# Grouped attention: where the value products stand among the transposes of a step

## The chip, the cores and the metric

One Trainium2 chip, eight cores, one launch. Every core computes half of the queries of one batch element (4 batch elements, 2 halves); the cores do not talk to each other. The time is device microseconds of the slowest core. TensorE is fed by one queue in program order; ScalarE, VectorE and GpSimd have a queue each; the engines meet through semaphores only.

## The reference

Four attention layers follow one another. What is computed, cut to its shape:

```python
x = L0(x, ctx)   # grouped attention: 32 query heads of 8 features, 8 key/value heads, 256 keys; output projection, residual, layer norm
x = L1(x, ctx)   # two cross attentions, 16 heads of 128 features, one learned key and value each; then an MLP of 1024
x = L2(x, ctx)   # one head of 256 features
x = L3(ctx, x)   # latents: 16 heads of 16 features, keys from ctx and x (512), masked; output projection, RMS norm, MLP

scores = einsum('bkgld,bksd->bkgls', q, k) * scale + mask
attn   = softmax(scores, axis=-1)
out    = einsum('bkgls,bksd->bkgld', attn, v)      # "value products" below
```

## The kernel before

The layers are stages one after another: the grouped attention (about 11 to 75 us of the span), a norm, two wide attentions (matmuls from 82 to 259 us), an MLP (from 264 us), the single head (from 281 us), the latent attention (297 to 332 us) and a last MLP. Layers L0 and L3 share one function, `small_head_attention` (L222): tiles of the first are named `gqa_`, of the second `latent_`. The change is inside this function, so it works at both places.

The function walks in steps. A step n takes four or two heads at once: `J` heads (4 in the grouped layer, 2 in the latent one) of 256 or 512 keys, which together give 1024 score columns for 128 queries. Four steps are a block: the 128 output features of one half of the heads, for one tile of 128 queries. The grouped layer has 16 steps in 4 blocks, the latent layer 8 steps in 2 blocks; after the last step the loop runs on for some empty steps, called the drain here. Per step, each engine's queue holds the following.

- TensorE (L423 to L465): the scores of step n + 2 (`score`, L401, matmul L413) into one of two score buffers; they wait for `maxed` of step n. Then the transposes of step n (L437), eight of 128 x 128 in two halves of four, each half into its own bank of `psT`. The first half waits for `exped` of step n and for `pt_first` of step n - 1, the second for `pt_second` of step n - 1: these say that the bank has been copied out. Between and behind the halves stand the value products (L452) of the block before: for each of two key tiles `t`, four matmuls with 32 output rows each, which sit side by side in the array (`tile_position`). Each of the four is two records in the trace. A block has eight such `t`, two in each of its four steps s = 0 to 3. At s = 0 they wait for both copies of the last step of their block. At the end of step s = 1 the reciprocals of the sums are transposed (L463), at s = 2 spread over the heads (L466).
- VectorE (L569 to L608): adds the mask to the scores of step n and takes the maximum (L585), then copies the transposes of step n - 2 out of `psT` (L596): both halves where n is even, the second alone where ScalarE has the first. At s = 1 come the reciprocals (L602) and the product with them (L607).
- ScalarE (L508 to L530): the exponentials of step n (L512), at s = 2 and 3 the small copies L518 and L523, and then the copy of the first half of step n - 1 (L529), at odd steps in the grouped layer and at even ones in the latent layer.
- `psT` is there once: each half of a step's transposes can only run when the same half of the step before has been copied. `PT`, which takes the copies and feeds the value products, is there twice, by block.

Steps 0 to 3 have no value products, since no block is behind them; the projections that feed the scores (`make`, L360) run among these steps instead. Loads and the weight preparation on GpSimd (L795, L1450) run beside the grouped stage and wait for nothing of it.

Of the kernel before, what the change touches and what calls it, by code (L numbers as in the profile page):

```python
# [19 lines left out]
P = 128  # L20
# [201 lines left out]
def small_head_attention(k, name, J, QT, queryT, keyTs, attnT, wq, wk, wv, bq, bk, bv_row, sel, mask_of,  # L222
# [17 lines left out]
    nc = k.nc  # L240
    NK = len(keyTs) * S
    ST = NK // P
    G = 4
# [3 lines left out]
    NB = KC * QT  # L247
    STEPS = 4 * NB
    TAIL = 6
    SM = 3  # L250
    PV = J * ST
# [6 lines left out]
    psC = k.ps(f"{name}_psC", [P, 2, BANK])  # L258
# [5 lines left out]
    Vpad = early.Vpad if early is not None else k.sb(f"{name}_Vpad", [P, ST, KC * G, J, 32])  # L264
    Sm = k.sb(f"{name}_Sm", [P, SM, 2 * BANK])
    PT = k.sb(f"{name}_PT", [P, 2, G, PV, P])
# [15 lines left out]
    pt_first = k.sem(f"{name}_pt_first")  # L282
    pt_second = k.sem(f"{name}_pt_second")
# [4 lines left out]
    R_ready = k.sem(f"{name}_R_ready")  # L288
    pv_done = k.sem(f"{name}_pv_done")
# [3 lines left out]
    S2, S3, T0, T1, C0, C1 = range(6)  # L293
# [3 lines left out]
    if SHARED:  # L297
        JOBS = [("k", 0, 0, T0, "dve", -2), ("q", 0, 0, T1, "dve", -2), ("ks", 0, 0, C0, "dve", -2),
                ("qs", 0, 0, C1, "both", -2), ("ks", 0, 1, S2, "dve", -2), ("qs", 0, 1, S3, "both", -2),
                ("q", 1, 0, T0, "dve", -2), ("v", 0, 0, T1, "dve", -2), ("ks", 1, 0, C0, "act", -1),  # L300
                ("qs", 1, 0, C1, "both", -1), ("ks", 1, 1, C0, "act", 0), ("qs", 1, 1, C1, "both", 0)]
    else:
        JOBS = [("k", 0, 0, T0, "dve", -2), ("q", 0, 0, T1, "dve", -2), ("ks", 0, 0, C0, "dve", -2),
                ("qs", 0, 0, C1, "both", -2), ("ks", 0, 1, S2, "act", -2), ("ks", 0, 2, S3, "dve", -2),
                ("k", 1, 0, T0, "dve", -2), ("q", 1, 0, T1, "dve", -2), ("ks", 0, 3, C0, "act", -1),
                ("qs", 1, 0, C1, "both", -1), ("ks", 1, 0, C0, "act", 0), ("ks", 1, 1, C1, "act", 0),
                ("v", 1, 0, C0, "dve", 1), ("ks", 1, 2, C1, "act", 1), ("ks", 1, 3, C1, "act", 2)]
# [4 lines left out]
    def wait_loaded(eng, what):  # L312

        for load in loads.get(what, []):
            eng.wait_ge(*load)

    def jobs_at(n):
        return [job for job in JOBS if job[5] == n]
# [11 lines left out]
    def wait_freed(eng, job):  # L330

        for taker in TAKERS[job[4]]:
            mine = [x for x in JOBS if taker in TAKERS[x[4]]]
            eng.wait_ge(freed[taker], mine.index(job) + 1)

    def named(kind, c, i):
        return next(job for job in JOBS if job[:3] == (kind, c, i))
# [13 lines left out]
    def steps():  # L351
        for n in range(STEPS + TAIL):
            yield n, n % 4, n // 4 - 1, n // 4 - 2

    with nc.Block() as block:
# [3 lines left out]
        def _(pe):  # L359
# [41 lines left out]
            def score(n):  # L401
                c, qt = block_of(n)
                g = n % 4
                if n == 1:
                    for b in (S2, S3):
                        wait_freed(pe, [x for x in JOBS if x[3] == b][-1])
                if n >= 2:
                    pe.wait_ge(maxed, n - 1)
                if qt == 0:
                    wait_freed(pe, named("ks", c, g // KB))  # L410
                    wait_freed(pe, named("qs", c, g // QB))
                for j, columns in heads(n):
                    ins = nc.tensor.matmul(psS[:, n % 2, columns], Qz[:, j, G * c + g, qt * P:(qt + 1) * P],  # L413
                                           Kst[:, G * c + g, :], start=True, stop=True)
                ins.then_inc(scored, 1)
# [7 lines left out]
            for n, s, u, _ in steps():  # L423
                if n + 2 < STEPS:
                    score(n + 2)
                for half in range(2):
                    if n < STEPS:
                        if n == 0 and half == 0:
                            wait_loaded(pe, "turn")
                            for b in (T0, T1):  # L430
                                wait_freed(pe, [x for x in JOBS if x[3] == b][-1])
                        if half == 0:
                            pe.wait_ge(exped, n + 1)
                        if n >= 1:
                            pe.wait_ge(pt_second if half else pt_first, n)
                        for t in range(4 * half, 4 * half + 4):
                            ins = nc.tensor.transpose(psT[:, t * P:(t + 1) * P], Sm[:, n % SM, t * P:(t + 1) * P],  # L437
                                                      ident)
                        ins.then_inc(turned, 1)
                    if 0 <= u < NB:  # L440
                        if s == 0 and half == 0:
                            pe.wait_ge(pt_first, 4 * u + 4)
                            pe.wait_ge(pt_second, 4 * u + 4)
                            if u == 0:
                                wait_freed(pe, named("v", len(keyTs) - 1, 0))
                                for b in (C0, C1):
                                    wait_freed(pe, [x for x in JOBS if x[3] == b][-1])
                            else:
                                pe.wait_ge(R_ready, u)
                        c, t = u // QT, 2 * s + half  # L450
                        for g in range(G):
                            ins = nc.tensor.matmul(psC[32 * g:32 * g + 32, u % 2, 0:P],  # L452
                                                   Vpad[:, t % ST, G * c + g, t // ST, :], PT[:, u % 2, g, t, :],
                                                   start=(t == 0), stop=(t == PV - 1), tile_position=(0, 32 * g))
                        if t == PV - 1:
                            ins.then_inc(pv_done, 1)
                for job in jobs_at(n):
                    make(job)
                if 0 <= u < NB and s == 1:
                    pe.wait_ge(rec_ready, u + 1)  # L460
                    if u >= 1:
                        pe.wait_ge(out_ready, u)
                    nc.tensor.transpose(psC[0:G * J, (u + 1) % 2, P:2 * P], rec[:, :], ident).then_inc(rec_turned, 1)  # L463
                if 0 <= u < NB and s == 2:
                    pe.wait_ge(recT_ready, u + 1)  # L465
                    nc.tensor.matmul(psC[:, (u + 1) % 2, 2 * P:3 * P], expand, recT[:, :], start=True, stop=True  # L466
                                     ).then_inc(rec_spread, 1)
# [65 lines left out]
        def _(dve):  # L533
            def take(job):
                kind, c, i, b, _, _ = job
                if kind in "kq":

# [1201 lines left out]
```

## Time and profile before

| | |
|---|---|
| median of 3 runs | 351.86 us (350.17 to 385.75) |
| profiled execution | 352.3 us, span 350.4 us on the slowest core |
| span of the cores | 344.0 to 350.4 us |
| TensorE busy | 298.1 us (85%), weight loads 257.7 us (74%) |
| VectorE busy | 212.8 us (61%) |
| ScalarE busy | 186.8 us (53%) |
| GpSimd busy | 124.8 us (36%) |

Busy time is the time in which an engine had an instruction running. The transposes L437 of the grouped stage are 21.5 us of TensorE's 298.1, with 6.5 us of idle time ahead of them, the exponentials L512 31.7 us of ScalarE's, the maxima L585 23.1 us of VectorE's. The windows of time named below are us from the start of the span; PE is TensorE's matmuls and PEld its weight loads.

### The profile page before, as it was taken

Reading aid. Unit: us, or ns where it says so; the run is one execution under the profiler, and the core shown is the slowest. Engines: PE = TensorE matmul, PEld = TensorE weight load, DVE = VectorE, ACT = ScalarE, POOL = GpSimd, SP = SyncE. Lnnn points to the kernel's source line nnn. Section 1 sums busy time; section 2 is a strip of 40 time slices with the busy share of each in tenths; the row PEclk is TensorE's granted clock in tenths of the full one; section 3 lists DMA queues with packets and bytes.
Section 4 is the critical chain, followed back from the end, with each engine's and each line's share of the span. In section 5 each row is a group of like instructions: output and inputs, shape, how many; then the busy total and the mean of one; then the engine's idle time right before and its main releaser. Section 6 shows DMA issues by size and latency. Waiting matters only on the chain. (4 is left out here: it accounts for less than half of the span.)

```text
span 350.4 us, 6283 instructions; the slowest of 8 cores (344.0 to 350.4 us)
## 1 busy us (share of the span) xinstructions
PE 298.1 (85%) x2208; PEld 257.7 (74%) x2208; DVE 212.8 (61%) x561; ACT 186.8 (53%) x512; POOL 124.8 (36%) x165
## 2 busy tenths in 40 slices
PE   2385999876889999999888999999988987888756
PEld 1284866544879999999677999999977765675445
DVE  4399888737478667676437766667731033778320
ACT  2049988815366555665524656656544241487242
POOL 9208422005373665658207566553400021000000
PEclk9998799995899999999969999999999999999978
DMA  7998840005269599657405725720110000600000
GB/s 195 261 347 309 234 156 4 1 2 182 67 177 308 194 306 345 206 166 242 139 2 156 262 95 176 245 62 0 54 67 2 0 1 0 242 0 2 0 2 15
DMA packets 10800, 45.77 MB, mean 131 GB/s; under 512 B 1169, under 2 KB 2065, under 8 KB 9362
## 3 DMA queue, kind: packets, MB, share of 16 engines
q1 hardware_dynamic: 7746, 30.09, 26.5%
q0 software_dynamic: 2592, 14.68, 13.0%
q10 hardware_dynamic: 432, 0.61, 0.7%
q8 instruction: 18, 0.29, 0.4%
q14 instruction: 12, 0.10, 0.1%
HBM read 45.24 MB, written 0.13 MB: 129 GB/s over the span
## 5 line engine op out<-in xcount | busy, mean ns | idle before, releaser
L1077 ACT ACTIVATE wide_psS<-wide_psS,wide_nmax 128x257 f32<-128x257 f32 x64 | 28.4, 444 | 50.4 <-DVE wide_nmax L1133 50.4
L795 POOL TENSOR_TENSOR wide_qkv<-wide_qkv_full,wide_qkv 128x768 fp32r<-128x768 f32 x22 | 40.0, 1841 | 16.7 <-DMA wide_qkv_full<-in_qkv 14.8
L900 POOL TENSOR_TENSOR wide_v<-wide_v_full,wide_v 128x512 fp32r<-128x512 f32 x16 | 20.5, 1280 | 54.5 <-ACT wide_v L1071 54.5
L512 ACT ACTIVATE gqa_Sm<-gqa_Sm,gqa_nmax 128x256 f32<-128x256 f32 x64 | 31.7, 498 | 3.5 <-DVE gqa_nmax L585 3.4
L989 PE MATMUL wide_psS<-wide_qk 128*128 128x258 f32 x192 | 31.0, 295 | 0.4 <-DVE wide_Pr L1143 0.4
L1012 PE MATMUL wide_psC<-wide_PT,wide_v 128*128 128x256 f32 x192 | 30.8, 296 | 0.0
L1116 DVE SCALAR_TENSOR_TENSOR wide_qk<-wide_psQ,cols,wide_qk 128x512 fp32r<-128x512 f32 x32 | 23.9, 745 | 11.1 <-ACT wide_qk L1064 11.1
L1022 PE MATMUL wide_psO<-wide_wo,wide_ctxT 128*128 128x256 f32 x128 | 30.3, 379 | 0.0
L1133 DVE TENSOR_REDUCE wide_nmax<-wide_psS 128x1 f32<-128x257 f32 x64 | 24.3, 418 | 8.0 <-PE wide_psS L989 8.0
L1064 ACT ACTIVATE wide_qk<-wide_psQ,cols 128x512 fp32r<-128x512 f32 x32 | 22.0, 688 | 13.0 <-PE wide_psQ L952 12.4
L1143 DVE TENSOR_SCALAR wide_Pr<-wide_psS,wide_rec 128x256 f32<-128x256 f32 x64 | 28.0, 480 | 1.1
L989 PEld LDWEIGHTS wide_psS<-wide_qk 128*128 128x128 f32 x192 | 26.3, 190 | 1.4 <-DVE wide_Pr L1143 0.8
L437 PE MATMUL gqa_psT<-consts,gqa_Sm 128*128 128x128 f32 x128 | 21.5, 300 | 6.5 <-ACT gqa_PT L529 3.1
L952 PE MATMUL wide_psQ<-cT_high,wide_qkv 128*128 128x256 f32 x88 | 18.9, 296 | 7.9 <-POOL cT_low L1233 4.6
L1012 PEld LDWEIGHTS wide_psC<-wide_PT,wide_v 128*128 128x128 f32 x192 | 25.0, 189 | 0.1
L1022 PEld LDWEIGHTS wide_psO<-wide_wo,wide_ctxT 128*128 128x128 f32 x128 | 23.0, 190 | 2.6
L585 DVE CUSTOM_DVE_ANT_0 gqa_Sm<-gqa_psS,mask 128x256 f32<-128x256 f32 x64 | 23.1, 418 | 2.1 <-PE gqa_psS L413 2.1
L1148 DVE TENSOR_TENSOR wide_PT<-wide_psT,wide_PT 128x512 fp32r<-128x512 f32 x32 | 21.8, 681 | 2.9 <-ACT wide_PT L1085 2.9
L437 PEld LDWEIGHTS gqa_psT<-consts,gqa_Sm 128*128 128x128 f32 x128 | 15.2, 151 | 10.4 <-issue 6.6
L952 PEld LDWEIGHTS wide_psQ<-cT_high,wide_qkv 128*128 128x128 f32 x88 | 13.8, 194 | 9.8 <-POOL cT_low L1233 5.0
L1085 ACT CAST wide_PT<-wide_psT 128x512 fp32r<-128x512 f32 x32 | 18.6, 582 | 3.3 <-PE wide_psT L1000 3.3
L1138 DVE RECIPROCAL wide_rec<-wide_sums 128x2 f32<-128x2 f32 x32 | 5.3, 166 | 23.9 <-ACT wide_psS L1077 23.9
(242 smaller groups left out, 721.7 us busy)
## 6 DMA issues: line engine op xcount, KB each, us to landing
wide_qkv_full<-in_qkv SPq DMA_DIRECT2D x16, 768.0 KB, 5.8
wide_qkv<-in_qkv POOLq DMA_DIRECT2D x11, 768.0 KB, 6.4
wide_wo<-in_wo SPq DMA_DIRECT2D x16, 256.0 KB, 4.5
wide_qkv_last<-in_qkv POOLq DMA_DIRECT2D x5, 768.0 KB, 4.8
value_rows<-in_bv SPq DMA_DIRECT2D x2, 1024.0 KB, 16.1
learned_value_rows<-in_bias_v SPq DMA_DIRECT2D x2, 1024.0 KB, 19.0
mlp_w<-in_w_fc SPq DMA_DIRECT2D x2, 1024.0 KB, 12.6
mlp_w<-in_mlp_w SPq DMA_DIRECT2D x2, 1024.0 KB, 6.6
```

The costliest lines, as they stand in the source:

```text
L437: ins = nc.tensor.transpose(psT[:, t * P:(t + 1) * P], Sm[:, n % SM, t * P:(t + 1) * P], ident)
L512: ins = nc.scalar.activation(Sm[:, n % SM, columns], Sm[:, n % SM, columns], ACT.Exp, bias=nmax[:, n % SM, j:j + 1], scale=-1.0, accum_out ...
L585: ins = nc.vector.tensor_tensor_reduce(Sm[:, n % SM, columns], psS[:, n % 2, columns], mask_of(block_of(n)[1]), -1.0, 3.4e38, ALU.add, ALU ...
L795: pool.tensor_tensor(self.qkv[g % self.QKV_RING][:, 1, piece], self.qkv_full[:, g % 2, piece], self.qkv[g % self.QKV_RING][:, 0, piece].bi ...
L952: ins = nc.tensor.matmul(psQ[:, kind * S:(kind + 1) * S], w.qkv[g % w.QKV_RING][:, x, o:o + P], src[y][:, c, :], start=(x, y, c) == (0, 0, 0),
L989: ins = nc.tensor.matmul(psS[:, n % RING, 0:KW], qk[:, h % QK, x, qt * P:(qt + 1) * P], qk[:, h % QK, y, S:S + KW], start=(x, y) == (0, 0) ...
L1012: ins = nc.tensor.matmul(psC[:, 0:S], v[:, h // 2 % 2, x, st, o:o + P], PT[:, h % 2, y, st, :], start=(x, y, st) == (0, 0, 0), stop=(x, y, ...
L1022: ins = nc.tensor.matmul(psO[:, t * D:(t + 1) * D], ctxT[:, (2 * p + c) % CTX, t * P:(t + 1) * P], w.wo[:, g % w.WO_RING, c, :], start=Fal ...
L1077: nc.scalar.activation(psS[:, n % RING, 0:KS], psS[:, n % RING, 0:KS], ACT.Exp, bias=nmax[:, n % 4:n % 4 + 1], accum_out=sums[:, h % 2, qt ...
L1116: nc.vector.scalar_tensor_tensor(out=qk[:, h % QK, 1, 0:2 * S], in0=psQ[:, :], scalar=bq[:, h:h + 1], in1=qk[:, h % QK, 0, 0:2 * S].bitcas ...
L1133: nc.vector.tensor_reduce(nmax[:, n % 4:n % 4 + 1], psS[:, n % RING, 0:KS], AXX, ALU.max, negate=True).then_inc(s.maxed, 1)
L1143: nc.vector.tensor_scalar(Pr[:, h % 2, qt, :], psS[:, (2 * h + qt) % RING, 0:S], rec[:, h % 2, qt:qt + 1], None, ALU.mult).then_inc(s.norm ...
```

## The change

On TensorE's queue the eight value-product matmuls of a step are taken out from between and behind the halves of the transposes, and stand together behind the scores of step n + 2 and ahead of the first half. Their waits (`pt_first` and `pt_second` of the block's last step, `R_ready`, at u = 0 the buffers' releases) move with them and now also stand ahead of the first half of the transposes. The two halves of the transposes keep their waits and follow each other directly. Nothing is added or removed, and no other engine's queue changes.

```diff
--- before.py
+++ after.py
@@ -423,8 +423,26 @@
             for n, s, u, _ in steps():
                 if n + 2 < STEPS:
                     score(n + 2)
-                for half in range(2):
-                    if n < STEPS:
+                if 0 <= u < NB:
+                    if s == 0:
+                        pe.wait_ge(pt_first, 4 * u + 4)
+                        pe.wait_ge(pt_second, 4 * u + 4)
+                        if u == 0:
+                            wait_freed(pe, named("v", len(keyTs) - 1, 0))
+                            for b in (C0, C1):
+                                wait_freed(pe, [x for x in JOBS if x[3] == b][-1])
+                        else:
+                            pe.wait_ge(R_ready, u)
+                    c = u // QT
+                    for t in (2 * s, 2 * s + 1):
+                        for g in range(G):
+                            ins = nc.tensor.matmul(psC[32 * g:32 * g + 32, u % 2, 0:P],
+                                                   Vpad[:, t % ST, G * c + g, t // ST, :], PT[:, u % 2, g, t, :],
+                                                   start=(t == 0), stop=(t == PV - 1), tile_position=(0, 32 * g))
+                    if s == 3:
+                        ins.then_inc(pv_done, 1)
+                if n < STEPS:
+                    for half in range(2):
                         if n == 0 and half == 0:
                             wait_loaded(pe, "turn")
                             for b in (T0, T1):
@@ -437,23 +455,6 @@
                             ins = nc.tensor.transpose(psT[:, t * P:(t + 1) * P], Sm[:, n % SM, t * P:(t + 1) * P],
                                                       ident)
                         ins.then_inc(turned, 1)
-                    if 0 <= u < NB:
-                        if s == 0 and half == 0:
-                            pe.wait_ge(pt_first, 4 * u + 4)
-                            pe.wait_ge(pt_second, 4 * u + 4)
-                            if u == 0:
-                                wait_freed(pe, named("v", len(keyTs) - 1, 0))
-                                for b in (C0, C1):
-                                    wait_freed(pe, [x for x in JOBS if x[3] == b][-1])
-                            else:
-                                pe.wait_ge(R_ready, u)
-                        c, t = u // QT, 2 * s + half
-                        for g in range(G):
-                            ins = nc.tensor.matmul(psC[32 * g:32 * g + 32, u % 2, 0:P],
-                                                   Vpad[:, t % ST, G * c + g, t // ST, :], PT[:, u % 2, g, t, :],
-                                                   start=(t == 0), stop=(t == PV - 1), tile_position=(0, 32 * g))
-                        if t == PV - 1:
-                            ins.then_inc(pv_done, 1)
                 for job in jobs_at(n):
                     make(job)
                 if 0 <= u < NB and s == 1:
```

## Rows read from the trace of the kernel before

**Rows 1.** Busy time by stretch: from:to, length, then busy us (instructions) per engine, clock.
```profile
31.90:39.50 7.60, 6.31 (x31) 5.93 (x32) 6.43 (x27) 7.54 (x28) 5.72 (x2) 0.55 0.83 265
...
44.60:55.31 10.71, 10.27 (x119) 7.02 (x115) 9.73 (x41) 9.37 (x36) 4.59 (x1) 1.00 0.30 98
...
66.02:71.99 5.97, 4.51 (x56) 2.72 (x53) 2.75 (x6) 3.56 (x12) 0.00 (x0) 1.00 0.00 0
...
318.00:328.50 10.50, 8.79 (x101) 5.37 (x101) 7.17 (x19) 5.44 (x16) 0.00 (x0) 1.00 0.01 2
```

**Rows 2.** Weight loads in order of time, grouped stage, one step: start, us, instruction, idle before.
```profile
48.07 0.53 PEld L413 LDWEIGHTS gqa_psS<-gqa_Kst,gqa_Qz 128*128 128x128 f32 x4
...
49.17 0.16 PEld L452 LDWEIGHTS gqa_psC<-gqa_PT,gqa_Vpad 128*32 128x32 f32 x8 [0.17 <-issue]
49.52 0.42 PEld L437 LDWEIGHTS gqa_psT<-consts,gqa_Sm 128*128 128x128 f32 x4 [0.20 <-issue]
50.11 0.16 PEld L452 LDWEIGHTS gqa_psC<-gqa_PT,gqa_Vpad 128*32 128x32 f32 x8 [0.17 <-issue]
50.47 0.53 PEld L413 LDWEIGHTS gqa_psS<-gqa_Kst,gqa_Qz 128*128 128x128 f32 x4 [0.20 <-DVE gqa_nmax L585]
```

**Rows 3.** Weight loads of the drain, grouped stage.
```profile
73.20 0.38 PEld L452 LDWEIGHTS gqa_psC<-gqa_PT,gqa_Vpad 128*32 128x32 f32 x16
```

**Rows 4.** Matmuls in order of time, latent stage, early step.
```profile
306.78 1.06 PE L437 MATMUL latent_psT<-consts,latent_Sm 128*128 128x128 f32 x8 [0.72 <-ACT latent_Sm L512]
307.60 1.17 PE L391 MATMUL latent_psC<-latent_kparts,l_sel 128*128 128x512 f32 x4
```

**Rows 5.** Matmuls in order of time, grouped stage.
```profile
40.64 0.43 PE L452 MATMUL gqa_psC<-gqa_PT,gqa_Vpad 128*32 128x128 f32 x8
...
44.61 0.28 PE L463 MATMUL gqa_psC<-consts,gqa_rec 128*16 128x128 f32 x1
...
45.80 0.63 PE L437 MATMUL gqa_psT<-consts,gqa_Sm 128*128 128x128 f32 x4 [0.44 <-ACT gqa_PT L529]
...
66.02 0.28 PE L463 MATMUL gqa_psC<-consts,gqa_rec 128*16 128x128 f32 x1
67.21 0.63 PE L437 MATMUL gqa_psT<-consts,gqa_Sm 128*128 128x128 f32 x4 [0.91 <-ACT gqa_PT L529]
...
71.99 1.08 PE L452 MATMUL gqa_psC<-gqa_PT,gqa_Vpad 128*32 128x128 f32 x32 [0.54 <-issue]
```

**Rows 6.** VectorE in order of time, grouped stage.
```profile
48.84 0.42 DVE L585 CUSTOM_DVE_ANT_0 gqa_Sm<-gqa_psS,mask 128x256 f32<-128x256 f32 x1 [0.74 <-PE gqa_psS L413]
...
50.22 0.69 DVE L596 COPY gqa_PT<-gqa_psT 128x512 f32<-128x512 f32 x1
...
51.24 0.42 DVE L585 CUSTOM_DVE_ANT_0 gqa_Sm<-gqa_psS,mask 128x256 f32<-128x256 f32 x1
...
52.62 1.28 DVE L596 COPY gqa_PT<-gqa_psT 128x512 f32<-128x512 f32 x2
53.82 0.41 DVE L585 CUSTOM_DVE_ANT_0 gqa_Sm<-gqa_psS,mask 128x256 f32<-128x256 f32 x1
```

**Rows 7.** ScalarE in order of time, grouped stage.
```profile
44.92 0.26 ACT L518 COPY gqa_recT<-gqa_psC 16x128 f32<-16x128 f32 x1 [0.80 <-PE gqa_psC L463]
...
48.17 0.27 ACT L523 COPY gqa_R<-gqa_psC 128x128 f32<-128x128 f32 x1 [0.54 <-PE gqa_psC L466]
```

**Rows 8.** GpSimd in order of time, after the grouped stage.
```profile
80.43 1.59 POOL L1233 TENSOR_TENSOR cT_low<-cT,cT_high 128x256 fp32r<-128x256 f32 x2 [25.79 <-ACT cT_high L1228]
```

**Rows 9.** Matmuls in order of time, latent stage, steps 4, 7 and drain.
```profile
318.19 0.63 PE L437 MATMUL latent_psT<-consts,latent_Sm 128*128 128x128 f32 x4 [0.80 <-DVE latent_PT L596]
...
326.14 0.63 PE L437 MATMUL latent_psT<-consts,latent_Sm 128*128 128x128 f32 x4 [0.94 <-ACT latent_PT L529]
...
328.54 1.08 PE L452 MATMUL latent_psC<-latent_PT,latent_Vpad 128*32 128x128 f32 x32 [0.47 <-issue]
```

**Rows 10.** Weight loads of one whole set of transposes, before step 4.
```profile
37.87 1.66 PEld L437 LDWEIGHTS gqa_psT<-consts,gqa_Sm 128*128 128x128 f32 x8
```

## The prediction

> **What bounds the kernel now.** I read the busy time by stretch first, then the queues of TensorE, VectorE and ScalarE in order of time through one block of the grouped stage, then the drain and the latent stage.
>
> The change touches only steps that carry value products: 4 to 15 of the grouped stage, 4 to 7 of the latent one. In them TensorE is the fullest engine: of one block of 10.71 us it is busy 10.27, VectorE 9.73, ScalarE 9.37, and the clock is at its upper level of 2.4 GHz [rows 1]. Nobody else is idle for long, so what TensorE gives back can only pay until the next engine is full. GpSimd and the loads wait for nothing here; GpSimd's first work after the stage waits for ScalarE's cast of the new context [rows 8], so an earlier end is handed on whole, twice: every later stage starts from the end of the one before it.
>
> Where does TensorE's step go? From scores to scores 2.40 us (48.07 to 50.47). The loads show a hole each time the queue changes between full-width matmuls and the 32-column value products: 0.17 us going in, 0.20 us coming out, and a step does it twice [rows 2]. Its own waits are few: 0.44 us in a block, ahead of the transposes of the step after the reciprocals' (L463), where ScalarE's copy is late, and 0.91 us at the same place in the last block [rows 5]. That copy is late because ScalarE stood 0.80 us for L463, which TensorE issues only when it is through with the step, and later 0.54 us for L466; VectorE stood 0.74 us for scores [rows 6, 7]. All three are waits for TensorE.
>
> **The change, term by term.**
>
> *Switches.* Two pairs of switches a step become one: 0.17 + 0.20 = 0.37 us less. Against it, eight loads take 0.16 us each time, sixteen in one lump 0.38 us [rows 2, 3], so 0.38 - 0.32 = 0.06 us more. Net 0.31 us a step: 2.40 becomes 2.09. That the two halves of the transposes lose nothing by being joined is seen where they already stand joined: eight in 0.82 us (306.78 to 307.60) [rows 4], against 0.42 twice [rows 2]. Over a block TensorE's work falls from 10.27 to 10.27 - 4 x 0.31 = 9.03 us.
>
> *The new bound of a block.* VectorE then has more to do than TensorE. Its block: four sets of maxima at 1.38 us (48.84 to 50.22), two single copies with, once, reciprocals and product behind it: 50.22 to 51.24 is 1.02 us for the three, and 0.61 us for the other copy (an estimate: half of a double one, as 52.62 to 53.82 is 1.20); two double copies at 1.20 [rows 6]. That makes 5.52 + 1.02 + 0.61 + 2.40 = 9.55 us. ScalarE's 9.37 us [rows 1] lies beside it. So a whole block takes at least 9.55 us, and at most some 10.4, if only the 0.31 us of one step arrive. I take 9.65: TensorE keeps about 0.6 us of slack for the waits that remain, and the wait of 0.44 us is now covered by the lump, which stands between the scores and the transposes, needs none of the new copies and takes 0.17 + 0.38 + 0.20 = 0.75 us. Two whole blocks lie between the L463 at 44.61 and that at 66.02 [rows 5]: 2 x (10.71 - 9.65) = 2.1 us.
>
> *The first block* has only two steps up to its L463 (40.0 to 44.61). Its lump waits for VectorE's copy as before, for the first products run at 40.64 in either order [rows 5], so the first transposes now stand behind it and come later; two steps of 0.31 us, less a little of that: 0.45 us (0 to 0.8).
>
> *The last block.* From 66.02 no scores are left. TensorE stands until 67.21 for ScalarE's copy [rows 5]; that hole of 1.19 us now takes the lump of 0.75. Then two steps' transposes run until the last copy lets the drain begin at 71.99. Out of this stretch go the two sets of products of the first of these steps, each 0.16 + 0.37 = 0.53 us, so 1.06; into it comes the second set of the other step, which stood behind the transposes and now stands ahead of them, 0.22 us (0.75 - 0.53). Net 0.8 us (0.5 to 1.1). The drain itself is unchanged.
>
> *The latent stage.* Steps 4 to 7, with 8.79 us busy of 10.50 [rows 1]. Transposes of step 4 waited 0.80 us for VectorE and those of step 7 0.94 us for ScalarE, and the drain starts at 328.54 [rows 9]. Switches give 4 x 0.31 = 1.2; step 4 loses 0.5, as its first half now stands behind a lump that needs the second copy too; the lump of step 7 fills a part of the 0.94, for about 0.5. Sum 1.2 us (0.5 to 1.7).
>
> *What the move adds.* Only TensorE's queue is touched; no DMA and no other queue. At s = 0 the lump's wait for the second copy of the step before now has the first half of the transposes queued behind it, and behind that the copies of VectorE and ScalarE. Price: up to 0.75 us at each of four places, two of them in the whole blocks, where it comes out of the slack of 0.6 us; I take it as covered there. No row shows this wait in this place; below nothing it cannot be, above 0.75 + 0.5 us a block neither, since the copy takes 0.69 us [rows 6].
>
> Sum: 2.1 + 0.45 + 0.8 + 1.2 = 4.55 us, of the profiled execution's 352.3 us: 347.75. The median shown, 351.86 us, lies 0.4 us lower, so I say **347.5 us**.
>
> **The rivals.**
>
> *The gain stays behind.* VectorE, ScalarE and `psT`, of which there is one, hand the time back and forth; a wait goes and turns up one engine further. For it: three engines within 0.9 us of each other [rows 1]. Against: each of the larger waits in the block is a wait for TensorE. It would leave a third to a half, so 2 us less: about 350 us.
>
> *Slower: the halves lose their cover.* Until now the products of the first `t` ran while VectorE and ScalarE emptied the second bank. If that bank is late in most steps, TensorE stands between the halves, where it had 0.36 us of work: 16 x 0.36 = 5.8 us, plus 0.75 us at the four block starts, 3.0, less the switches, 16 x 0.31 = 5.0: 3.8 us more, 356 us. It decides from the point where TensorE waits for the second bank in more than every second step. Against it: the trace shows six waits ahead of transposes in these sixteen steps, all before first halves; the four largest are 45.80, 67.21, 318.19 and 326.14 [rows 5, 9].
>
> *More comes back.* Blocks of 9.5 us, nothing lost at block starts, the latent stage at 1.7: 6 to 7.5 us, about 345.
>
> *Slower by the clock.* TensorE will be idle for a short while in each step, which it isn't now. In the stretch from 31.90 to 39.50 its granted clock was 0.55, which is mostly the lower level of 1.2 GHz, after it had stood for copies and exponentials before that; one set of eight transposes' loads took 1.66 us there [rows 1, 10], twice 0.84. With steps of about 4 us instead of 2.09 a block would take over 16 us; three blocks make the kernel some 17 us slower, 369 us. Against it: from 66.02 to 71.99 TensorE was busy 4.51 of 5.97 us, in the latent steps 8.79 of 10.50, both with the clock at 1.00 [rows 1], and the new block is fuller than that, 9.03 of 9.65.
> The Trainium skill ("TensorE: Matmul & The Clock Gate", on the second failure mode of the clock gate) speaks against the change here: a kernel whose TensorE pauses briefly between groups of matmuls, waiting on PSUM, was seen to go back and forth between the levels. By it the sum would be this rival's; by the rows above it is the forecast's.
>
> *The change does nothing.* Not open: the queue order is the program's.
>
> **How the numbers follow.** Forecast 0.60, gain mostly left behind 0.20, more 0.06, slower for lost cover 0.11, clock 0.03. The forecast's own range, from the ends of its terms, is 345.8 to 349.6. To hold 8 in 10, I go up to 350.9 for the second case and down to 344.8: 344.8 to 350.9. Two per cent, about what a measurement of this kernel can tell from no change, is 7.0 us: below 344.8 or above 358.9. Faster by more than that needs the upper end of the third case, 0.06; slower needs the clock or a lost cover at twice its price, 0.05; the rest, 0.89, is within.
>
> **What would show it.** Right: weight loads of the products in lumps of sixteen at some 0.38 us, one hole in and one out per step; the time between two L463 of the grouped stage 9.5 to 9.8 us instead of 10.71; from the last L463 to the drain 5.1 to 5.4 us instead of 5.97; ScalarE's waits for L463 and L466 down by half or more; VectorE without waits over 0.3 us in the whole blocks; the grouped stage shorter by 3.3 us, the latent one by 1.2. Wrong: waits of TensorE ahead of second halves, holes between scores and products in steps other than s = 0, or a granted clock under 1.00 between 40 and 72 us. If the stages shrink and the total doesn't, the end of the grouped stage was not what the norm waits for.

## The result, and the profile after

The changed kernel takes 346.74 us, the median of four runs (346.44 to 348.98), beside 352.37 us for the kernel before, also the median of four (350.17, 351.86, 352.88 and 385.75). The run of 385.75 us fell in a slower state that this chip shows now and then whatever the kernel, and no ratio in this text counts such a run. The ratio is 0.988 with a 95% interval of 0.984 to 0.992: faster by 1.2%, which is clear of the noise and still within the 2% band. The profiled execution took 346.79 us. Its slowest core spans 344.8 us; the cores lie between 339.3 and 344.8, where they lay between 344.0 and 350.4.

From the page of the changed kernel: the span, the busy time by engine, and two groups of its part 5 (busy us, mean ns of one, then the idle time of the engine ahead of the group).

```profile
span 344.8 us, 6283 instructions; the slowest of 8 cores (339.3 to 344.8 us)
...
PE 291.1 (84%) x2208; PEld 255.8 (74%) x2208; DVE 209.6 (61%) x561; ACT 186.5 (54%) x512; POOL 125.0 (36%) x165
...
L586 DVE CUSTOM_DVE_ANT_0 gqa_Sm<-gqa_psS,mask 128x256 f32<-128x256 f32 x64 | 23.0, 417 | 0.0
L455 PE MATMUL gqa_psT<-consts,gqa_Sm 128*128 128x128 f32 x128 | 18.4, 288 | 4.8 <-DVE gqa_PT L597 2.1
```

The transposes (L455, before L437) cost TensorE 18.4 us of busy time instead of 21.5, and 4.8 us of idle time ahead of them instead of 6.5. The maxima (L586) waited 2.1 us for scores before and wait for nothing now. By stretch, core 4, columns as in [rows 1]; the first stretch is the first whole block but for its last 0.15 us, the second is the second whole block, the third the last block up to the drain, the fourth lies in the latent stage:

```profile
42.70:52.00 9.30, 8.95 (x116) 7.27 (x115) 9.17 (x41) 9.08 (x37) 3.24 (x1) 1.00 0.51 213
52.15:61.65 9.50, 9.08 (x117) 7.40 (x115) 9.49 (x41) 9.32 (x38) 1.21 (x1) 1.00 0.01 3
61.65:66.81 5.16, 3.93 (x53) 2.78 (x51) 3.25 (x10) 3.56 (x14) 0.00 (x0) 1.00 0.00 0
314.00:324.00 10.00, 8.12 (x122) 6.13 (x126) 7.07 (x18) 5.24 (x16) 0.00 (x0) 1.00 0.01 2
```

A whole block is 9.50 us (the first one 9.42, with TensorE busy 9.06 of it) where it was 10.71 [rows 1]. In the block of 9.50 us TensorE is busy 9.08, VectorE 9.49, ScalarE 9.32; all three are now all but full, and the clock stays at 1.00, its upper level. The last block is 5.16 us instead of 5.97. TensorE's queue on the same core, through the second whole block, the last one and the start of the drain:

```profile
52.15 0.27 PE L464 MATMUL gqa_psC<-consts,gqa_rec 128*16 128x128 f32 x1
52.18 0.72 PE L413 MATMUL gqa_psS<-gqa_Kst,gqa_Qz 128*128 128x256 f32 x4
...
54.84 0.74 PE L413 MATMUL gqa_psS<-gqa_Kst,gqa_Qz 128*128 128x256 f32 x4
55.51 0.64 PE L439 MATMUL gqa_psC<-gqa_PT,gqa_Vpad 128*32 128x128 f32 x16
56.09 1.09 PE L455 MATMUL gqa_psT<-consts,gqa_Sm 128*128 128x128 f32 x8
56.93 0.72 PE L413 MATMUL gqa_psS<-gqa_Kst,gqa_Qz 128*128 128x256 f32 x4
58.08 0.65 PE L439 MATMUL gqa_psC<-gqa_PT,gqa_Vpad 128*32 128x128 f32 x16 [0.42 <-ACT gqa_PT L530]
58.65 1.09 PE L455 MATMUL gqa_psT<-consts,gqa_Sm 128*128 128x128 f32 x8
...
61.65 0.27 PE L464 MATMUL gqa_psC<-consts,gqa_rec 128*16 128x128 f32 x1
...
62.84 1.06 PE L455 MATMUL gqa_psT<-consts,gqa_Sm 128*128 128x128 f32 x8 [0.34 <-ACT gqa_PT L530]
...
66.81 1.08 PE L439 MATMUL gqa_psC<-gqa_PT,gqa_Vpad 128*32 128x128 f32 x32 [0.90 <-ACT gqa_PT L530]
```

A step without a wait is 54.84 to 56.93, 2.09 us; it was 2.40 [rows 2]. The block of 9.50 us holds one hole, 0.42 us at 58.08, ahead of the lump of the block's first step (s = 0). The hole of 0.44 us ahead of the transposes two steps later [rows 5] is gone. The weight loads of the same stretch show what a lump costs:

```profile
54.84 0.54 PEld L413 LDWEIGHTS gqa_psS<-gqa_Kst,gqa_Qz 128*128 128x128 f32 x4
55.51 0.38 PEld L439 LDWEIGHTS gqa_psC<-gqa_PT,gqa_Vpad 128*32 128x32 f32 x16
56.08 0.86 PEld L455 LDWEIGHTS gqa_psT<-consts,gqa_Sm 128*128 128x128 f32 x8 [0.20 <-issue]
```

Sixteen loads take 0.38 us as in [rows 3]; from the last score's load, 54.84 + 0.54 = 55.38, to the lump are 0.13 us, and behind it stands the hole of 0.20 us. There is one such pair in a step. VectorE and ScalarE, same core, around the hole and at the step of L464:

```profile
57.28 0.69 DVE L597 COPY gqa_PT<-gqa_psT 128x512 f32<-128x512 f32 x1
57.89 0.24 DVE L603 RECIPROCAL gqa_rec<-gqa_sums 128x16 f32<-128x16 f32 x1
58.05 0.23 DVE L608 TENSOR_TENSOR xT<-gqa_psC,gqa_R 128x128 f32<-128x128 f32 x1
58.19 0.41 DVE L586 CUSTOM_DVE_ANT_0 gqa_Sm<-gqa_psS,mask 128x256 f32<-128x256 f32 x1
```

```profile
52.46 0.26 ACT L519 COPY gqa_recT<-gqa_psC 16x128 f32<-16x128 f32 x1 [0.18 <-PE gqa_psC L464]
...
57.21 0.56 ACT L530 COPY gqa_PT<-gqa_psT 128x512 f32<-128x512 f32 x1
```

The hole can be read off these two queues. The transposes ahead of it end at 56.09 + 1.09 = 57.18; VectorE's copy of their second half runs from 57.28 to 57.97; the lump starts at 58.08. That is a round trip of 0.90 us from the end of the transposes, and TensorE has only its scores, up to 57.65, to fill it. The profile names ScalarE's copy as the releaser, but that one ended at 57.21 + 0.56 = 57.77, 0.2 us before VectorE's. The same round trip in the first whole block is 0.83 us, and its hole 0.35. ScalarE's wait for L464 fell from 0.80 us [rows 7] to 0.18, its wait of 0.54 us for the spread is gone. In the latent stage, TensorE:

```profile
314.53 0.65 PE L439 MATMUL latent_psC<-latent_PT,latent_Vpad 128*32 128x128 f32 x16 [1.34 <-DVE latent_PT L597]
...
321.40 1.06 PE L455 MATMUL latent_psT<-consts,latent_Sm 128*128 128x128 f32 x8 [0.36 <-ACT latent_PT L530]
...
323.45 1.08 PE L439 MATMUL latent_psC<-latent_PT,latent_Vpad 128*32 128x128 f32 x32 [0.99 <-DVE latent_PT L597]
```

The three holes answer to 0.80, 0.94 and 0.47 us before [rows 9]: the first and the third grew, the second shrank.

**Where the time came from.** Two whole blocks: 21.41 us from the first to the third reciprocal transpose before, 18.92 (42.73 to 61.65) now, 2.49 us less. The last block: 0.81 less. From the first scores (22.67 us before, 21.15 after) to the first L464: 21.94 and 21.58, 0.36 less. The latent stage, from its first scores to its output projection: 29.30 and 28.42, 0.88 less. Together 4.54 us. The slowest core's span fell by 5.6. The rest of 1.1 us is scatter outside the changed stages: the first scores started 1.5 us earlier, the stages between the grouped and the latent one took 1.0 us more and what follows the latent stage 0.5 less. These stretches differ from core to core in both kernels: the first scores start at 18.9 to 22.7 us, and the stages between take 225.1 to 228.2. The grouped and the latent stage hardly do: 52.7 to 53.3 and 29.3 us before, 48.6 to 49.4 and 28.4 after, on all eight cores. The mean span of the eight cores fell by 4.6 us, from 346.7 to 342.1, and the ratio of 0.988 is 4.2 us of 351.

### The profile page after: what moved, and what is told of

The parts are those of the page before. It is cut to its first block and busy times, and to the rows that moved or that the text cites. A ratio compares the mean times of both kernels' runs of the same rounds, so it can differ in the third digit from the quotient of the medians.

```text
span 344.8 us, 6283 instructions; the slowest of 8 cores (339.3 to 344.8 us)
## 1 busy us (share of the span) xinstructions
PE 291.1 (84%) x2208; PEld 255.8 (74%) x2208; DVE 209.6 (61%) x561; ACT 186.5 (54%) x512; POOL 125.0 (36%) x165
## 5 line engine op out<-in xcount | busy, mean ns | idle before, releaser
L1078 ACT ACTIVATE wide_psS<-wide_psS,wide_nmax 128x257 f32<-128x257 f32 x64 | 28.4, 444 | 50.2 <-DVE wide_nmax L1134 50.2
L586 DVE CUSTOM_DVE_ANT_0 gqa_Sm<-gqa_psS,mask 128x256 f32<-128x256 f32 x64 | 23.0, 417 | 0.0
L455 PE MATMUL gqa_psT<-consts,gqa_Sm 128*128 128x128 f32 x128 | 18.4, 288 | 4.8 <-DVE gqa_PT L597 2.1
L953 PEld LDWEIGHTS wide_psQ<-cT_high,wide_qkv 128*128 128x128 f32 x88 | 13.8, 194 | 10.3 <-POOL cT_low L1234 5.0
L455 PEld LDWEIGHTS gqa_psT<-consts,gqa_Sm 128*128 128x128 f32 x128 | 14.3, 145 | 8.2 <-issue 6.0
```

What stands on the lines that cost most here:

```text
L586: ins = nc.vector.tensor_tensor_reduce(Sm[:, n % SM, columns], psS[:, n % 2, columns], mask_of(block_of(n)[1]), -1.0, 3.4e38, ALU.add, ALU ...
L953: ins = nc.tensor.matmul(psQ[:, kind * S:(kind + 1) * S], w.qkv[g % w.QKV_RING][:, x, o:o + P], src[y][:, c, :], start=(x, y, c) == (0, 0, 0),
L1078: nc.scalar.activation(psS[:, n % RING, 0:KS], psS[:, n % RING, 0:KS], ACT.Exp, bias=nmax[:, n % 4:n % 4 + 1], accum_out=sums[:, h % 2, qt ...
```

## The experiments

Twelve kernels ran. The reading common to all is the length of a block of the grouped stage, from one reciprocal transpose to the next, and of its steps, from scores to scores (the last one, s = 1, up to the reciprocal transpose). Edits are shown cut to the lines that carry them. All on core 4, second whole block (the kernel before: core 6, first whole block):

| kernel | s=2 | s=3 | s=0 | s=1 | block us | ratio to before (95%) |
|---|---|---|---|---|---|---|
| before | 3.43 | 2.40 | 2.41 | 2.43 | 10.70 | |
| changed | 2.66 | 2.09 | 2.57 | 2.15 | 9.50 | 0.988 (0.984 to 0.992) |
| e2 split, ahead | 3.07 | 2.38 | 2.86 | 2.44 | 10.77 | 0.998 (0.995 to 1.001) |
| e3 lump between | 3.29 | 2.10 | 2.41 | 2.67 | 10.50 | 0.998 (0.996 to 1.001) |
| e4 lump behind | 3.14 | 2.11 | 2.42 | 2.41 | 10.11 | 0.992 (0.989 to 0.995) |
| e9 behind, reciprocals first | | | | | 9.63 | 0.985 (0.979 to 0.990) |
| e10 lump one step later | 2.65 | 2.10 | 2.07 | 2.70 | 9.55 | 0.983 (0.979 to 0.986) |

### The same again, and the two parts of the change apart

The change does two things: it joins the products, and it moves them ahead of the transposes. e1 is the changed kernel again, on the chip of the next three.

> The changed kernel again, beside the three that follow on the same chip. Ratio to before 0.984 to 0.990; between the first and the third L464 of the grouped stage 18.9 us (two blocks of 9.4 to 9.5) where before has 21.4.

Measured: 346.33 us beside 351.63, ratio 0.987 (0.984 to 0.990); blocks of 9.42 and 9.50 us.

**e2** moves without joining: the products stay in two sets, each ahead of a half of the transposes. The edit is written against the kernel before.

```diff
-turn(0); values((2 * s,)); turn(1); values((2 * s + 1,))
+values((2 * s,)); turn(0); values((2 * s + 1,)); turn(1)
```

Here and below `turn` stands for a half of the transposes, `values` for the products of the given t, with their waits.

> Order of a step: scores, products of the first t, first half of the transposes, products of the second t, second half. Products stand ahead as in the changed kernel, but the array is switched twice a step as before. Theory A (the switches pay): TensorE's block stays at 10.27 us of work, only its wait of 0.44 us is covered; a block takes 10.3 us, the whole gains 1.5 to 2 us (ratio 0.995). Theory B (the place pays: work ahead of the transposes covers the wait for ScalarE's copy): blocks of 9.9 us or less, 3.5 us or more gained (ratio under 0.990).

Measured: 351.23 us, ratio 0.998 (0.995 to 1.001). Core 4, TensorE:

```profile
52.26 0.27 PE L473 MATMUL gqa_psC<-consts,gqa_rec 128*16 128x128 f32 x1
...
58.88 0.43 PE L441 MATMUL gqa_psC<-gqa_PT,gqa_Vpad 128*32 128x128 f32 x8 [0.43 <-issue]
...
63.03 0.27 PE L473 MATMUL gqa_psC<-consts,gqa_rec 128*16 128x128 f32 x1
```

The block is 10.77 us, longer than either theory allowed (10.3, or 9.9 and less). The place alone gives nothing: it moves the hole of 0.44 us [rows 5] to the block's start, 0.43 us, and a step stays at 2.38. Joining is needed.

**e3** joins and leaves the lump between the halves; **e4** puts it behind both.

```diff
+turn(0); values((2 * s, 2 * s + 1)); turn(1)      # e3
+turn(0); turn(1); values((2 * s, 2 * s + 1))      # e4
```

> Order of a step: scores, first half of the transposes, all eight products, second half. One lump and one pair of switches as in the changed kernel, but nothing of it ahead of the first half. Theory A: TensorE's block is 9.0 us of work and has 0.5 us of slack below VectorE's, so the wait of about 0.44 us comes back and is mostly hidden: blocks of 9.5 to 9.8 us, 4 to 5.5 us gained (ratio 0.985 to 0.989). Theory B: the cover is gone: blocks over 10.2 us, 2.5 us or less gained (ratio 0.993 or more).

> Order of a step: scores, both halves of the transposes, then all eight products. One pair of switches; at a block's start the transposes no longer stand behind the products' wait. L463 comes behind the lump. Theory A: blocks of 9.5 to 9.8 us, 4 to 5.5 us gained; in the latent stage step 4 gains its half microsecond back, the last block loses it as the lump no longer fills the wait. Theory B: blocks over 10.2 us, 2.5 us or less gained.

Measured: e3 350.88 us, 0.998 (0.996 to 1.001); e4 348.54 us, 0.992 (0.989 to 0.995). TensorE of e3, core 4, one block:

```profile
51.03 0.27 PE L472 MATMUL gqa_psC<-consts,gqa_rec 128*16 128x128 f32 x1
...
52.22 0.63 PE L459 MATMUL gqa_psT<-consts,gqa_Sm 128*128 128x128 f32 x4 [0.44 <-ACT gqa_PT L538]
...
57.31 0.63 PE L459 MATMUL gqa_psT<-consts,gqa_Sm 128*128 128x128 f32 x4 [0.15 <-ACT gqa_PT L538]
...
59.91 0.63 PE L459 MATMUL gqa_psT<-consts,gqa_Sm 128*128 128x128 f32 x4 [0.34 <-DVE gqa_PT L605]
...
61.53 0.27 PE L472 MATMUL gqa_psC<-consts,gqa_rec 128*16 128x128 f32 x1
```

Weight loads of e4, core 4, the transposes of the same four steps:

```profile
55.66 0.85 PEld L459 LDWEIGHTS gqa_psT<-consts,gqa_Sm 128*128 128x128 f32 x8 [0.62 <-issue]
...
58.15 0.89 PEld L459 LDWEIGHTS gqa_psT<-consts,gqa_Sm 128*128 128x128 f32 x8
...
60.60 0.85 PEld L459 LDWEIGHTS gqa_psT<-consts,gqa_Sm 128*128 128x128 f32 x8 [0.28 <-issue]
...
62.91 0.95 PEld L459 LDWEIGHTS gqa_psT<-consts,gqa_Sm 128*128 128x128 f32 x8 [0.18 <-issue]
```

In both, a step without a wait is 2.10 and 2.11 us, as short as the changed kernel's 2.09: joining gives its 0.3 us wherever the lump stands. But in three of four steps the transposes wait for a bank of `psT` that the copies haven't emptied, at a point where the changed kernel's queue still has the lump to work through: 0.44, 0.15 and 0.34 us in e3, smaller ones but for the first in e4. The two parts don't add up: of a block the place alone takes nothing, joining alone 0.2 (e3) or 0.6 us (e4), both together 1.2. e3 lies where theory B had it, above 10.2 us; e4, at 10.11, lies between the two. So neither the theory that the switches alone explain the gain nor the one that the place alone does can stand. Of these three places for the lump, only the one ahead of the transposes kept the full price of joining; e9 below keeps most of it in another way.

### The two stages apart

```diff
+if name == "gqa":       # e6: "latent"
+    values((2 * s, 2 * s + 1)); turn(0); turn(1)
+else:
+    turn(0); values((2 * s,)); turn(1); values((2 * s + 1,))
```

> The changed order in the grouped stage alone; the latent stage keeps the order of before. From the traces the grouped stage gives 3.7 us (34.0 to 30.3 us from its first value product to its last) and the latent one 0.9 us: ratio 0.988 to 0.991. If the total gains less than 3 us, the end of the grouped stage is not handed on whole.

> The changed order in the latent stage alone. Its first value product to its last: 11.5 us instead of 12.4, and what comes before the last products is as early; total 0.9 to 1.3 us less, ratio 0.996 to 0.998.

Measured: e5 347.3 us, 0.988 (0.985 to 0.992), blocks of 9.44 and 9.50 us; e6 350.48 us, 0.998 (0.996 to 1.000), blocks of 10.73 and 10.72. The grouped stage brings nearly all, and the latent stage 0.8 us with an interval that just reaches nothing; its trace said 0.9, and in e6 the stage is 28.4 us on every core where it is 29.3 in e5 and in the kernel before.

### Which engine is the bound of a block

The prediction took VectorE. Both were loaded a little more in the steps of the grouped stage. **e7** writes one transpose a second time in each step, 4 in a block; **e8** lets VectorE copy 128 x 16 numbers inside SBUF to a spare tile once a step.

```diff
-for t in range(4 * half, 4 * half + 4):                                                        # e7
+for t in [*range(4 * half, 4 * half + 4)] + ([7] if half and n >= 4 and name == "gqa" else []):
 ...
+if n >= 4 and name == "gqa":                                                                   # e8
+    nc.vector.tensor_copy(spare[:, n, :], ident[:, 0:16])
```

> The changed kernel with one transpose more per step (a repeat of the last one, same result) in steps 4 to 15 of the grouped stage: 0.11 us more for TensorE per step, 0.42 us per block. If VectorE and ScalarE bound the block: it goes into TensorE's slack, a block stays at 9.4 to 9.6 us. If TensorE still bounds it: 9.85 to 9.95 us.

> The changed kernel with one copy of 128x16 more per step on VectorE, behind the maxima, in steps 4 to 15 of the grouped stage (its result is not used). It should take 0.1 to 0.16 us. If VectorE bounds the block, a block grows by four times that, 0.4 to 0.65 us, to 9.85 to 10.1 us; if TensorE bounds it, it stays under 9.6.

Measured in e7: 348.87 us (a single run), blocks of 9.86 and 9.93 us. TensorE and VectorE, core 4:

```profile
50.39 0.27 PE L472 MATMUL gqa_psC<-consts,gqa_rec 128*16 128x128 f32 x1
...
56.52 0.65 PE L441 MATMUL gqa_psC<-gqa_PT,gqa_Vpad 128*32 128x128 f32 x16 [0.43 <-issue]
...
60.32 0.27 PE L472 MATMUL gqa_psC<-consts,gqa_rec 128*16 128x128 f32 x1
```

```profile
55.73 0.69 DVE L605 COPY gqa_PT<-gqa_psT 128x512 f32<-128x512 f32 x1 [0.31 <-PE gqa_psT L459]
```

The expectation for a bound at TensorE, 9.85 to 9.95 us, is what came. Four transposes of 0.11 us are about 0.43, and the block grew by 9.93 - 9.50 = 0.43: all of it arrives. The hole at the block's start stays at 0.43 us although ScalarE and VectorE have more time, because VectorE's copy, which ends it, itself waits 0.31 us for the transposes. The ring closes through TensorE: its work, and once in a block the round trip that it has nothing to fill with.

Measured in e8: 353.3 us (a single run), a time that says little, as copies were blocked in it (last section). The first whole block is spoiled by this on every core; in the second no copy is blocked. VectorE on core 0, reciprocals to reciprocals, and one of the added copies:

```profile
52.74 0.24 DVE L614 RECIPROCAL gqa_rec<-gqa_sums 128x16 f32<-128x16 f32 x1
54.41 0.17 DVE L600 COPY gqa_spare<-consts 128x16 f32<-128x16 f32 x1
...
62.44 0.24 DVE L614 RECIPROCAL gqa_rec<-gqa_sums 128x16 f32<-128x16 f32 x1
```

9.70 us, 0.2 more than without the addition, and VectorE has no hole left. It is neither of the two outcomes that were expected, 9.85 and more or under 9.6, since an added copy delays the next start by only 0.08 us. Its own work in the changed kernel, by the distance from one start to the next where nothing waits, is 16 maxima of 0.343, six copies of 0.605, the reciprocals 0.16 and the product 0.14: 9.4 us. Four added copies make this 9.7, which is what the block took on VectorE. TensorE's own block, from L473 to L473, is 9.70 or 9.71 us on four cores, but 9.55 on core 0 and 9.50 on cores 4, 5 and 6. This is the only block of e8 without a blocked copy and it follows a disturbed one, so it isn't shown that every block would settle at 9.7. What the two runs show together: TensorE has no slack at all, and VectorE, at 9.4 us of work in 9.5, next to none.

### Taking the round trips away

**e9** starts from e4 and issues the reciprocals' transpose and the spread ahead of the lump, right behind the transposes, so ScalarE is released earlier.

```diff
 turn(0); turn(1)
+# reciprocal transpose (s == 1), spread (s == 2)
 values((2 * s, 2 * s + 1))
-# reciprocal transpose (s == 1), spread (s == 2)
```

> As the order with the lump behind the transposes, but the reciprocals' transposes and their spreading (L463, L466) go ahead of the lump instead of behind it. Theory C (a block is a loop through TensorE: a hole opens wherever TensorE comes to work whose copy has just been started; the lump has to stand in the hole): ScalarE is released 0.6 us earlier at L463, the hole of 0.44 us ahead of the transposes of the next step goes, those of about 0.26 us stay: blocks of 9.6 to 9.8 us where the lump behind had 10.11. Theory A (only the number of switches counts, the rest is chance): no change from 10.1.

Measured: 346.24 us, 0.985 (0.979 to 0.990). The two whole blocks fall from 10.12 and 10.11 to 9.80 and 9.63 us. Core 4:

```profile
58.77 1.16 PE L459 MATMUL gqa_psT<-consts,gqa_Sm 128*128 128x128 f32 x8 [0.32 <-DVE gqa_PT L605]
```

The hole of 0.62 us on the loads ahead of the transposes at s = 2, the largest of e4, is gone; one of 0.32 us is left in the block. With this, "behind" is 0.38 and 0.13 us a block above "ahead", and its total is the same within the noise. Most of what e4 had lost came from the late release of ScalarE, not from the place of the lump as such.

**e10** takes away the hole of the changed kernel itself: the products of a block run one step later, so that no lump needs the copies of the step directly before it.

```diff
+pu, ps = (n - 5) // 4, (n - 5) % 4
-values((2 * s, 2 * s + 1))    # of block u
+values((2 * ps, 2 * ps + 1))  # of block pu
```

> The changed order, but every value product one step later: a block's lumps run at steps s = 1, 2, 3 and 0 of the next block. At a block's start the lump then belongs to the block before and waits for nothing. Theory C: the holes of 0.35 and 0.42 us at the block starts, 0.9 us ahead of the first lump and 0.9 us ahead of the drain are filled; blocks shrink only to VectorE's own sum of 9.40 us (9.4 to 9.45), the two whole blocks lose 0.1 us together; the first block 0.3, the drain 0.6, in the latent stage 0.9: 1.5 to 2.5 us less than the changed kernel, ratio to before 0.979 to 0.984. Theory D (VectorE alone is the bound, the holes are slack): not over 0.6 us less than the changed kernel.

Measured: 345.27 us, 0.983 (0.979 to 0.986). Core 4, TensorE, and of VectorE the product and the copy that ends the hole:

```profile
58.32 1.16 PE L461 MATMUL gqa_psT<-consts,gqa_Sm 128*128 128x128 f32 x8 [0.41 <-DVE gqa_PT L607]
```

```profile
55.91 0.29 DVE L618 TENSOR_TENSOR xT<-gqa_psC,gqa_R 128x128 f32<-128x128 f32 x1
...
57.49 1.28 DVE L607 COPY gqa_PT<-gqa_psT 128x512 f32<-128x512 f32 x2
```

The step s = 0 is down from 2.57 to 2.07 us, and s = 1 is up from 2.15 to 2.70: the hole has moved one step on, and the block is 9.55 us. Here VectorE ends it. It starts its double copy at 57.49 straight behind its maxima, though the transposes had long been there (they ended at 56.86), and the first of its two halves is out only some 0.64 us later. So the block stands at VectorE's 9.4 us plus 0.16: the product at 55.91 waits for the last lump of its block, which the shift has moved to 55.20 to 55.85. It starts 0.09 us later than it would straight behind the reciprocals and takes 0.07 us longer up to the next maximum. The expectation of a shorter block missed by this wait. That of a shorter drain of the grouped stage missed too: from the third reciprocal transpose to the output projection both kernels take 8.69 us. The kernel as a whole was still a little faster than the changed one, by about 1 us though the intervals of the two ratios overlap, and the traces place it: the latent stage is 27.8 us on all eight cores instead of 28.4, and the grouped stage, from first scores to output projection, 48.8 us in the mean of the cores instead of 49.0, with all of its gain ahead of the first L474.

**e11** puts e7's extra transpose on top of e10, to see whether TensorE had slack there.

> The shifted order with one transpose more per step in steps 4 to 15 of the grouped stage, 0.42 us a block. With the order of the changed kernel this cost 0.43 us a block, and the hole at the block's start stayed. Theory C: here the hole is gone and TensorE has about 0.3 us of real slack below VectorE's 9.40: blocks of 9.5 to 9.6 us, 0.1 to 0.2 more than the shifted order without it. If the cost had nothing to do with the hole: again 0.42 us more, 9.85.

Measured: 346.88 us (a single run), blocks of 9.88 us, 0.33 more than e10. Core 4, TensorE and VectorE:

```profile
59.87 1.27 PE L461 MATMUL gqa_psT<-consts,gqa_Sm 128*128 128x128 f32 x9 [0.30 <-DVE gqa_PT L607]
```

```profile
57.46 0.29 DVE L618 TENSOR_TENSOR xT<-gqa_psC,gqa_R 128x128 f32<-128x128 f32 x1 [0.16 <-PE gqa_psC L443]
```

0.1 of the 0.43 us was taken up by slack, not the 0.2 to 0.3 that the theory of a full VectorE had asked for. By the distances from start to start, VectorE has 0.48 us of holes in this block, 0.17 for the transposes and 0.31 at the product, which again waits for the last lump, now later: 9.4 + 0.48 = 9.88. So the shift ties VectorE to TensorE at another place, and what is added to TensorE still arrives. This is read from the rows and was not tested by a run of its own.

**e12** is e10 with ScalarE's single copies of the latent stage at odd steps instead of even ones, as the grouped stage has them.

```diff
-lambda n: n % 2 == 0      # latent stage: steps whose first half ScalarE copies
+lambda n: n % 2 == 1
```

> The shifted order, and in the latent stage ScalarE copies the first half of the transposes of odd steps instead of even ones, so that the last step of each block has its two halves copied by two engines at a time (0.6 us instead of 1.2). The drain starts about 0.5 us earlier than in the shifted order alone, step 4 up to 0.5 us earlier: 0.4 to 1.0 us less than it.

Measured: 344.01 us (six runs, 342.86 to 345.66), ratio 0.980 (0.976 to 0.984). The latent stage, from first scores to output projection, is 26.5 us; it was 27.8 in e10, 28.4 in the changed kernel. That is 1.3 us less than e10, where 0.4 to 1.0 was expected. The kernel beats both kernels of this case. The drain's products wait 0.26 us in it instead of 0.42, but 0.95 of the 1.3 us is gained earlier, between the first scores and the transposes of step 4: their wait is 0.23 us instead of 0.80, and that of step 1 is gone.

## Why the prediction was right, and where it was not

Forecast: 347.5 us within 344.8 to 350.9; measured 346.74. The forecast was within the band of 2% and so is the result. The sum of terms was 4.55 us, the traces say 4.54. That the two agree so closely is in part luck: the whole blocks gave 0.4 us more than forecast, the latent stage 0.3 and the first block 0.1 less. Term by term:

- **Switches**, 0.31 us a step: holds. A step without a wait went from 2.40 to 2.09 us, and TensorE's work in a block to 9.06 and 9.08 us, forecast 9.03. The lump alone, in e3 and e4, gives the same steps.
- **The new bound of a block** is the step that failed. The forecast took VectorE at 9.55 us, and 9.65 for the block. VectorE's work is 9.4 us: the term "1.02 us for the three", copy, reciprocals and product, was read from start to start in the kernel before and held a short wait; the same three take 0.91 us now (57.28 to 58.19). And TensorE was given 0.6 us of slack. It had none: e7 gave it 0.43 us more work, and the block grew by 0.43. The block of 9.50 us is 9.08 us of work and 0.42 of a hole that nothing fills.
- **The block-start wait** was put at up to 0.75 us and "covered there". It is there, 0.35 and 0.42 us, and is not covered: it is what separates the work of 9.08 from the block of 9.50. The forecast of a block came out near because two errors went against each other: VectorE's bound was 0.15 us too high, and TensorE's own end, 9.5, was not seen to be the later one. Two blocks gave 2.5 us instead of 2.1.
- **The wait of 0.44 us** ahead of the transposes behind L463 was said to be covered by the lump: holds, there is no hole at that place.
- **First block** 0.45 us: it gave 0.36 on these two cores and 0.6 in the mean of all eight, so its size holds within the scatter. **Last block** 0.8: it gave 0.81.
- **Drain** unchanged: holds, 3.53 us from its products to the output projection in both; the wait ahead of it rose from 0.54 to 0.90 us, and that is inside the last block's figure.
- **Latent stage** 1.2 us: mis-sized, 0.9 in the trace and 0.8 in e6. The two waits that were named moved as said: 0.80 to 1.34 us, 0.94 to 0.36. What was left out is the wait ahead of the drain, 0.47 to 0.99 us: an earlier end of TensorE's steps left the last copy where it was.

Of what was to show it: VectorE has no wait over 0.2 us in the whole blocks, the lumps load in 0.38 us, and the time from the last L464 to the drain, 5.16 us, is within the 5.1 to 5.4 named. The grouped stage is shorter by 3.7 us where 3.3 was named, the latent one by 0.9 instead of 1.2. ScalarE's wait for L464 fell by three quarters. The time between two L464, 9.42 and 9.50, is at and just under the lower end of "9.5 to 9.8".

The rivals. *More comes back* had the blocks right, 9.5 us, but not the latent stage at 1.7. *The gain stays behind* is what e3 shows with the lump between the halves: it gives 0.2 of 1.2 us a block. *Lost cover* did not occur: the eight transposes of a step take 1.09 us as one run in every step of the whole blocks, with no wait ahead of the second half. *The clock*: granted 1.00 in each stretch above, also with TensorE busy 3.93 of 5.16 us. The warning of the Trainium skill ("TensorE: Matmul & The Clock Gate", on the second failure mode) about a TensorE that pauses between groups of matmuls was not borne out at holes of 0.3 to 1.3 us. The mechanism of this rival does exist, at longer holes: in e8, where blocked copies made TensorE stand after 4 us of full work, the granted clock fell to its lower level for a while behind holes of 1.95, 2.58, 3.16 and 3.89 us (about 0.6 in the mean of the next 4 us), and stayed at 1.00 behind holes of 1.83 and 1.93 (one hole each on six cores). At the lower level eight transposes took 1.94 us instead of 1.09.

What stays open: whether e10's product, given room, would let the block down to VectorE's 9.4 us, and where e8's block would settle without blocked copies.

## What to carry to other kernels

When narrow matmuls that share the array stand between full-width ones, joining them saves a pair of holes for every group that is joined to another, here 0.37 us. In these runs the whole of that time was kept only where the queue's order also covered the round trips (e10 and the changed kernel), and most of it where the waiting engine was released early (e9). A round trip is end of the transposes, copy out of a PSUM bank that exists once, next use, here 0.8 to 0.9 us. Before moving such a lump, write down for each place in the loop what the engine still has to do while that copy runs; a place with less than the round trip was here a hole of the difference in every block, 0.42 us where 0.47 us of scores stood against 0.90. And take an engine's minimum from the distances of instructions that nothing delays, or its slack comes out wrong by as much as the waits inside.

## What the runs showed of the hardware

In e8 the small copy that VectorE makes inside SBUF, 0.16 to 0.17 us otherwise, took 3.99 us at one place on core 0. VectorE and GpSimd, same core:

```profile
45.42 3.99 DVE L600 COPY gqa_spare<-consts 128x16 f32<-128x16 f32 x1
49.33 1.27 DVE L608 COPY gqa_PT<-gqa_psT 128x512 f32<-128x512 f32 x2
```

```profile
44.85 4.53 POOL L1462 TENSOR_TENSOR value_rows<-value_rows,learned_value_rows 128x2048 f32<-128x2048 f32 x1 [9.12 <-DMA learned_value_rows<-in_bias_v]
```

It ended at 49.41, when the GpSimd addition ended at 49.38. The same happened twice on each of the eight cores, with copies of 1.66 to 4.24 us: each of the sixteen ended 0.02 to 0.04 us after the addition inside which it had begun. VectorE's maxima and copies, which read PSUM, ran in their usual 0.42 and 0.69 us beside the same addition in the kernel before (core 6, from 50.05) and in the changed one (core 4, from 48.76). The Trainium skill ("SBUF — State Buffer", section "SBUF: two separate sides") describes a pair of ports that VectorE and GpSimd share under an exclusive lock, held for a whole instruction; the trace agrees, with 3.99 us for a copy of 0.17.
